# Loads of an attention stage issued one stage earlier, and another order of work between turns in a rotary attention stage

### What does this kernel compute?

```python
x = x + _L1_ffn_ref(_layernorm(x, axis=-1), L1_ffn_w12, L1_ffn_w3, L1_ffn_gate_w)
x = x + _L2_xattn_ref(_layernorm(x, axis=-1), ctx_1024, ctx_1024, L2_xattn_Wq, ...)
...
x = x + _L3_xattn_ref(ctx_1024, _layernorm(x, axis=-1), L3_xattn_gamma_x, ...)

def _L2_xattn_ref(query, key, value, Wq, bq, Wk, bk, Wv, bv):
    q = query @ Wq + bq
    k = key @ Wk + bk
    v = value @ Wv + bv
    scores = jnp.einsum('bse,bte->bst', q, k) / inv_scale
    attn = jax.nn.softmax(scores, axis=-1)
    return jnp.einsum('bst,bte->bse', attn, v)

def _L3_xattn_ref(x, latents, gamma_x, beta_x, gamma_l, beta_l, Wq, Wkv, Wo):
    xn, ln = layer_norm(x, gamma_x, beta_x), layer_norm(latents, gamma_l, beta_l)
    q = (ln @ Wq).reshape(b, m, h, d)
    k_x, v_x = split(xn @ Wkv)
    k_x = rope_rotate_k(k_x)
    k, v = concat([k_x, k_l]), concat([v_x, v_l])
    attn = jax.nn.softmax(jnp.einsum('bhid,bhjd->bhij', q * scale, k), axis=-1)
    return jnp.einsum('bhij,bhjd->bhid', attn, v).reshape(b, m, INNER) @ Wo
```

### What was edited?

Weights, biases and the first two pairs of context of the single-head stage get tensors that are also alive during the feed-forward stage in front, whose DMA queue issues their loads behind its own. Tensors and semaphores shared in this way are released behind the single-head stage, with a clear and a barrier of their own. The single-head stage turns the first pair's context ahead of its own normalised rows, through three other banks (two of the scores', one of the sums'), and ScalarE alone copies the eight chunks out. In the rotary stage, a quad that follows a filled "between" job projects first and turns probabilities afterwards; the sums of a slot are split otherwise about the between job; and the placing of new queries (four copies) and the rounding of the sequence's own keys move on ScalarE behind the next quad's probability copy.

```diff
--- before.py
+++ after.py
     NC = len(CHUNKS)
     HALVES = [(0, 2 * BANK), (2 * BANK, KEYS - 2 * BANK)]
     QUADS = [list(range(q, min(q + 4, KT))) for q in range(0, KT, 4)]
-    PIECES = [[range(0, 2), range(2, 4), range(4, 6), range(6, 7)], [range(7, 9), range(9, 11), range(11, 13), range(13, KT)]]
+
+    HALF = KT // 2
+    SPLIT = {0: ((2, 0), (1, 1), (2, 0), (1, 0)), 1: ((2, 0), (1, 1), (2, 0), (1, 0)),
+             2: ((2, 0), (1, 1), (2, 0), (1, 0)), 3: ((2, 0), (2, 0), (1, 1), (1, 0))}
     LAST = BATCHES // 2 - 1
...
 
-            def sum_context(pair, parity, group, part, piece, turned, tiles=slice(None)):
+            def sum_context(pair, parity, group, tiles, turned):
 
                 b = pair * 2 + parity
-                if part == 0 and piece == 0 and tiles.start is None:
+                if tiles.start == 0:
                     pe.wait_ge(a_free, turned)
                     pe.wait_ge(rows_ready, b + 1)
                     pe.wait_ge(own_loaded[parity], 16 * (pair + 1))
                     if b or group:
                         pe.wait_ge(sums_kept, b * GROUPS + group)
-                for k in PIECES[part][piece][tiles]:
+                for k in tiles:
                     n = tile_of_keys[k][1]
                     mm = nc.tensor.matmul(sums[:, 0:GCOLS], rows[0:n, parity, k, :], probT[0:n, group, k, :],
                                           start=(k == 0), stop=(k == KT - 1))
-                if part == 1 and piece == len(PIECES[1]) - 1 and tiles.start is None:
+                if tiles.stop == KT:
                     mm.then_inc(sums_done, 1)
 
...
                     turns, projects = not (first and t == 0), not (last and t == R - 1)
                     scores(pair, parity, t, first and t == 0)
                     back, group, part = sums_of_slot(t)
+                    tile = part * HALF
                     for j in range(len(QUADS)):
+                        sums, between = not (first and back), BETWEEN[t].get(j)
+                        ahead, behind = SPLIT[t][j]
+
+                        if projects and j - 1 in BETWEEN[t]:
+                            project(*following(pair, parity, t), j)
                         if turns:
                             turn_probs(*preceding(pair, parity, t), j)
-                        if projects:
+                        if projects and j - 1 not in BETWEEN[t]:
                             project(*following(pair, parity, t), j)
                         if first and t == 0 and j < len(LATE):
                             late(j)
-                        sums, between = not (first and back), BETWEEN[t].get(j)
-
                         if sums:
-                            sum_context(*(before if back else (pair, parity)), group, part, j, turned, slice(None, 1))
+                            sum_context(*(before if back else (pair, parity)), group, range(tile, tile + ahead), turned)
                         if between == "queries":
                             if parity == 1 and not last:
                                 make_queries(pair + 1)
...
                                 output(pair - 1)
                         elif between is not None and not last:
                             turn_context(*after, between)
-                        if sums:
-                            sum_context(*(before if back else (pair, parity)), group, part, j, turned, slice(1, None))
+                        if sums and behind:
+                            sum_context(*(before if back else (pair, parity)), group, range(tile + ahead, tile + ahead + behind), turned)
+                        tile += ahead + behind
                     if t % 2 == 0:
                         turned = lane["A"].count()
 
...
                 act.drain()
                 nc.scalar.copy(keys_hi[:, parity, c0:c0 + n], turned[:, c % 2, 0:n]).then_inc(keys_rounded, 1)
 
-            def keep_queries(pair):
-
+            def take_queries():
                 emptied(nc.scalar.copy(asked[:], take()[:]))
+
+            def place_queries(pair):
+
                 act.drain()
                 for q in range(4):
                     part = slice(32 * q, 32 * q + 32)
...
                     for j in range(len(QUADS)):
                         if turns:
                             keep_probs(preceding(pair, parity, t)[2], j)
+                        if BETWEEN[t].get(j - 1) == "queries" and not last:
+                            if parity == 1:
+                                place_queries(pair + 1)
+                            keep_own(*after)
                         if j == 0:
                             exps(pair, parity, t)
                         if first and t == 0 and j < len(LATE):
...
                         between = BETWEEN[t].get(j)
                         if between == "queries":
                             if parity == 1 and not last:
-                                keep_queries(pair + 1)
-                            if not last:
-                                keep_own(*after)
+                                take_queries()
                         elif between == "output":
                             if parity == 0 and pair:
                                 keep_output(pair - 1)
...
 
         @block.sync
         def _(sp):
...
             def during(pair, parity):
 
                 sp.wait_ge(rows_ready, pair + 1)
-                load_staged(pair + 2, parity)
-
-            for dst, src in ((wq, "Wq"), (wk, "Wk"), (wv, "Wv")):
-                sp.dma_start(dst[:], w[src]).then_inc(w_loaded, 16)
-            with nc.allow_non_contiguous_dma("bias column"):
-                sp.dma_start(bq[:], column(w["bq"])).then_inc(w_loaded, 16)
-            load_staged(0, 0)
-            sp.dma_start(bv_rows[:], w["bv"].partition_broadcast(P)).then_inc(bias_loaded, 16)
-            load_staged(1, 1)
+                opening.load_staged(sp, pair + 2, parity)
+
             during(0, 0)
             with sp.Fori(0, (PAIRS - 2) // 2 - 1) as j:
                 during(2 * j + 1, 1)
                 during(2 * j + 2, 0)
             during(PAIRS - 3, 1)
 
-        LOADS = 4
 
         @block.tensor
         def _(pe):
             lane = lanes()
 
-            pe.wait_ge(w_loaded, 16 * LOADS)
+            pe.wait_ge(w_loaded, opening.W_LOADS)
             for n, source in enumerate((wq, wk)):
                 turn = nc.tensor.transpose(score[:, n * P:(n + 1) * P], source[:], core.ident[:])
             turn.then_inc(w_turned, 1)
+
+            def first_context(n):
+
+                h, c = ALL_CTX[n]
+                if n >= len(first_banks):
+                    pe.wait_ge(first_kept, n - len(first_banks) + 1)
+                bank = first_banks[n % len(first_banks)]
+                c0, size_of = CHUNKS[c]
+                for k in range(c0 // P, -(-(c0 + size_of) // P)):
+                    size = tile_of_keys[k][1]
+                    turn = nc.tensor.transpose(bank[:, k * P - c0:k * P - c0 + size], staged[0:size, 0, h, k, :],
+                                               core.ident[0:size, 0:size])
+                turn.then_inc(first_full, 1)
+
+            pe.wait_ge(staged_loaded[0], 64)
+            for n in range(len(ALL_CTX)):
+                first_context(n)
             turn_tiles_pe(nc, pe, core.ident[:], y[:], lane_bank[0:2], y_ready, 1, y_turned, by_halves=True)
             pe.wait_ge(w_kept, 1)
             nc.tensor.matmul(score[:, BANK:BANK + D], wT[:, 0, :], wT[:, 1, :], start=True, stop=True)
...
 
-            turn_context(0, 0, ALL_CTX)
             make_queries(0)
+            pe.wait_ge(first_kept, len(ALL_CTX))
             emptied()
             step(0, 0, 0, 0, first=True)
             with pe.Fori(0, (PAIRS - 2) // 2) as j:
...
         @block.scalar
         def _(act):
             lane = lanes()
+
+            def keep_first(n):
+
+                h, c = ALL_CTX[n]
+                c0, size = CHUNKS[c]
+                act.wait_ge(first_full, n + 1)
+                nc.scalar.copy(keysT[:, h, c0:c0 + size], first_banks[n % len(first_banks)][:, 0:size]).then_inc(first_kept, 1)
+
+            keep_first(0)
             normalize_halves_act(nc, act, core.eps(EPS_5), TILES, square, stats, var_ready, std_ready, 0)
+            for n in range(1, len(ALL_CTX) - 2):
+                keep_first(n)
             act.wait_ge(w_turned, 1)
             nc.scalar.copy(wT[:].rearrange("p n d -> p (n d)"), score[:, 0:2 * P]).then_inc(w_kept, 1)
+            for n in range(len(ALL_CTX) - 2, len(ALL_CTX)):
+                keep_first(n)
             keep_turned_act(nc, act, yT, lane_bank[0:2], y_turned, 1, yT_kept)
             act.wait_ge(w_turned, 2)
             nc.scalar.copy(fold_qk[:], score[:, BANK:BANK + D])
...
-            act.wait_ge(w_loaded, 16 * LOADS)
-            keep_context(ACT_CTX)
             keep_queries()
...
 
             def copy_rows(pair, parity):
 
-                if isinstance(pair, int) and pair < 2:
```

(78 more changed lines are left out.)

6 lines of the change are left out of this document (removed).

### What did one profiled run look like?

The page is one execution under the profiler, slowest core; times in us unless marked ns, Lnnn a source line. Parts: engine busy times, 40 slices in busy tenths (PEclk is TensorE's granted clock), DMA queues, the critical chain, the costliest instruction groups (busy, mean ns, idle before and its releaser), DMA issues. The chain is left out here.

```text
span 2899.4 us, 43919 instructions
## 1 busy us (share of the span) xinstructions
PE 2575.8 (89%) x16307; PEld 2149.0 (74%) x16307; DVE 1792.9 (62%) x3737; ACT 1632.2 (56%) x2861; POOL 1403.3 (48%) x1112
## 2 busy tenths in 40 slices
PE   5999998687999999999958795878999999999767
PEld 4899988476999999999957564775666676666546
DVE  7888874545555555545535446437888888888262
ACT  4888884335666666666623343325666666665332
POOL 1787774112666666666600260206566665665040
PEclk9999999788999999999978897888999999999775
DMA  3323321013111111110001240211000000000000
GB/s 109 104 75 99 105 59 36 14 30 87 35 35 35 35 29 41 29 42 24 12 8 42 72 114 16 59 32 58 13 24 13 24 21 16 24 13 1 25 1 15
DMA packets 222574, 117.83 MB, mean 41 GB/s; under 512 B 21368, under 2 KB 217632, under 8 KB 222368
## 3 DMA queue, kind: packets, MB, share of 16 engines
q1 hardware_dynamic: 222368, 115.11, 14.4%
HBM read 100.39 MB, written 13.64 MB: 39 GB/s over the span
## 5 line engine op out<-in xcount | busy, mean ns | idle before, releaser
L846 POOL TENSOR_TENSOR L_xattn_held<-L_xattn_held,L_xattn_shift 128x512 f32<-128x512 f32 (+1 forms) x613 | 762.8, 1290 | 296.5 <-ACT L_xattn_shift L766 296.4
L564 PEld LDWEIGHTS L_xattn_acc<-L_xattn_rows,L_xattn_held 128*128 128x128 f32 (+2 forms) x5120 | 618.4, 192 | 34.8 <-DVE L_xattn_mixed L949 9.2
L564 PE MATMUL L_xattn_acc<-L_xattn_rows,L_xattn_held 128*128 128x129 f32 (+2 forms) x5120 | 627.9, 275 | 5.6 <-DVE L_xattn_mixed L949 5.6
L970 DVE TENSOR_TENSOR L_xattn_running<-L_xattn_ring,L_xattn_running 128x512 f32<-128x512 f32 (+1 forms) x384 | 264.2, 688 | 268.7 <-PE L_xattn_ring L546 257.0
L1600 POOL TENSOR_TENSOR L_xattn_projected<-L_xattn_along,L_xattn_crossed 128x512 f32<-128x512 f32 (+1 forms) x256 | 271.6, 1072 | 280.9 <-DVE L_xattn_crossed L1667 279.1
L756 ACT ACTIVATE L_xattn_held<-L_xattn_held 128x512 f32<-128x512 f32 (+2 forms) x640 | 400.4, 631 | 0.2
L749 ACT COPY L_xattn_held<-L_xattn_ring 128x512 f32<-128x512 f32 (+1 forms) x416 | 243.3, 585 | 227.9 <-DVE L_xattn_running L970 193.3
L544 PE MATMUL L_xattn_ring<-L_xattn_queries_hi,L_xattn_keys_hi 128*128 128x512 f32 (+2 forms) x640 | 281.7, 440 | 3.4 <-DVE L_xattn_keys_lo L874 2.0
L546 PE MATMUL L_xattn_ring<-L_xattn_queries_hi,L_xattn_keys_lo 128*128 128x512 f32 (+2 forms) x640 | 254.0, 397 | 0.0
L545 PE MATMUL L_xattn_ring<-L_xattn_queries_lo,L_xattn_keys_hi 128*128 128x512 f32 (+2 forms) x640 | 253.6, 396 | 0.0
L1316 PE MATMUL L_xattn_sums<-L_xattn_probT,L_xattn_rows 128*128 128x256 f32 (+2 forms) x896 | 249.7, 386 | 0.6 <-ACT L_xattn_mixed L1492 0.6
(11 more groups left out here) (575 smaller groups left out, 4866.6 us busy)
## 6 DMA issues: line engine op xcount, KB each, us to landing
L_xattn_raw<-in_ctx SPq DMA_DIRECT2D x16, 768.0 KB
context_normalised<-L_xattn_fresh SPq DMA_DIRECT2D x16, 768.0 KB
L_xattn_rows<-context_normalised SPq DMA_DIRECT2D x16, 768.0 KB
L_xattn_fresh<-in_ctx SPq DMA_DIRECT2D x16, 768.0 KB
L_xattn_rows<-in_ctx SPq DMA_DIRECT2D x16, 768.0 KB
L_xattn_staged<-in_ctx SPq DMA_DIRECT2D x16, 768.0 KB
L_xattn_xhat<-context_normalised SPq DMA_DIRECT2D x16, 768.0 KB
L_ffn_w<-in_L_ffn_W SPq DMA_DIRECT2D x2, 896.0 KB, 5.4
```

The source lines that it names most:

```text
L564: mm = nc.tensor.matmul(acc[:, c // 2, c % 2 * WIDE:(c % 2 + 1) * WIDE], held[0:n, u % 2, k, c * P:(c + 1) * P], rows[0:n, b % 2, k, :], s ...
L846: nc.gpsimd.tensor_tensor(tile, tile, shift[0:keys_of_tile[k]], ALU.subtract).then_inc(shifted, 1)
L970: seen = nc.vector.tensor_tensor(most, bank, most, ALU.max)
```

### What were the times without the change?

| | |
|---|---|
| time before, median of 3 runs | 2897.18 us (2894.28 to 2900.27) |
| profiled execution, its own time | 2901.51 us |
| span of the profiled execution | 2899.4 us |
| mean granted TensorE clock | 0.933 |
| busy in the span: PE, DVE, ACT, POOL | 2575.8, 1792.9, 1632.2, 1403.3 us |
| rotary stage, 2030 to 2640 us: PE, DVE, ACT, POOL busy | 583.11, 503.50, 391.07, 380.33 us of 610 |
| granted TensorE clock there | 1.00 |
| opening of the single-head stage, 1625 to 1650 us: PE, DVE, ACT busy | 11.76, 11.38, 6.46 us of 25 |
| granted TensorE clock there | 0.80 |

### What was predicted before the run?

TensorE was taken to bound the rotary stage (busy 583 of 610 us), and loads to hold up the single-head opening. Terms: 5.5 + 9 + 6 = 20.5, less 2, is 18.5 us, giving 2878.5 us, range 2866 to 2890.

### Did it help?

Run time went down by 1.0%.

| | before | after |
|---|---|---|
| time, median of 4 runs taken in turn | 2898.72 us (2894.28 to 2902.74) | 2869.68 us (2866.59 to 2870.86) |
| ratio, 95% interval | | 0.9899 (0.9881 to 0.9916) |
| span of the profiled execution | 2899.4 us | 2868.1 us |
| mean granted TensorE clock | 0.933 | 0.934 |
| busy in the span: PE, DVE, ACT, POOL | 2575.8, 1792.9, 1632.2, 1403.3 us | 2561.4, 1788.1, 1633.5, 1403.8 us |

The kernel became 29 us faster. A stage's length in the table runs from one stage's last update of the latents to the next one's. Of the 31.3 us between the two spans, 23.4 lie in the rotary stage and 7.5 in the single-head stage; the other stages sum to 0.4.

What follows compares the result with a forecast made beforehand.

Steps and rivals of the forecast that it cites:

- Opening: Second single-head stage: first scores 10.5 us into it instead of 16.9, 6.5 us less; net 5.5 after the added barrier.
- The extra barrier: Opening of the second single-head stage: the added barrier takes back some 1 us of the 6.5 us.
- Waits behind turned context: Rotary stage: TensorE's idle time before turning probabilities, behind copies of turned context; projections fill it, 9 of 14.9 us saved.
- Queries: Rotary stage: 2.50 us of query placing, seven times, moves behind the awaited probability copy; saves 6 of 12.7 us.
- The key chain: Rotary stage: for the key chain of VectorE and GpSimd, 2 us taken off the summed gain of 20.5 us.
- The other side: Rotary stage: new order only exchanges waits, costing 45 us against 33 gained, about 2909 us; slower 0.04.

Runs made afterwards that it cites:

- the one with three sums between turns: The change with query copies spread, and three sums instead of one projection behind the first context turn in slots with turned context; 2877.36 us (0.9923).

### Why was the prediction right?

The forecast was a gain of 18.5 us, to 2878.5 us; it came to 29 us, to 2869.68 us. The direction and the causes were right, and the sizes were too small, the rotary stage's above all: 13 us net were forecast there and 23.4 came. The range held since its lower end lay 12.5 us below its middle.

**The main cause.** In the rotary stage, which TensorE bounds, one PSUM bank passes between turns of probabilities, turns of context and new queries, and ScalarE must empty it each time. Projecting first behind such a job, and placing queries behind the next probability copy, gives that hand-over other work to hide under. The stage fell from 778.2 to 754.8 us, 23.4 of the 29 us; with the new rotary stage alone the kernel took 2871.81 us beside 2901.42. Per middle pair of sequences the new order with the new split of the sums saves 1.8 us (91.3 to 89.5), the placing another 1.0 (to 88.5).

**Opening: 5.5 us net forecast, 7.5 us found in the stage, 5.7 in a second trace.** The forecast had the first scores at 10.5 us into the stage, with ScalarE's copies, table load and folding 8 to 10 us in a row; they came at 9.21 us instead of 16.88. TensorE started to turn 0.28 us into the stage, so ScalarE copied from 1.32 us on, beside the normalising of the rows. That 9.21 is below the forecast goes with the clock: the granted clock was 0.86 in the stage's first 12 us, and in the second trace of this kernel, at 0.63, the first scores came at 11.04 us. Over seven traces of the new opening they came at 9.2 us with 0.86, at 10.1 with 0.72 and at 11.0 to 11.1 with 0.63. With the early loads alone and the old turning order they came at 13.49 us (clock 0.57). So the loads are worth 3.4 us and the turning order 2.4 to 4.3, less at a like clock. The extra barrier, counted as 1 us without a row for it, cost about 0.4: the next stage's first instruction came 2.43 us behind the start of the last update instead of 2.06.

**Waits behind turned context: 9 us forecast.** By TensorE's matmul rows it is 8.0 (14.9 to 6.9). By slots, the time from the start of one tile's scores to the next tile's, new order and split are worth 1.8 us in a pair, some 13 us over the stage. This is the mis-sized term, and the failing step was to price the waits by matmul rows: a matmul's modelled end covers part of the wait behind it. The row of one sum lasts 0.38 us, and where nothing is waited for the next matmul starts 0.22 us after its start, so a wait behind a sum is shown 0.16 us too short. The Trainium skill, "Perfetto Trace Analysis", section "Tensor Engine Instruction (MATMUL, LD_WEIGHTS)", says that the profiler estimates a matmul's end from its size and does not observe it; this trace agrees (0.38 us of row, 0.22 us until the next start). In a middle pair, at the full clock throughout, the 2.8 us saved are 1.5 us of idle time and 1.4 of "busy" time, with no work removed. Over the stage the idle rows of these waits fell by 11.2 us, the busy time of its 3508 matmuls by 13.0 (718.92 to 705.91, some 3.7 of it in the first pair, where the clock differs too), the weight-load waits by 25.3 (71.3 to 46.0), the stage by 23.4.

**Queries: 6 of 12.7 us forecast, for placing them behind the next probability copy.** That move alone saved 1.14 us in a pair (slots 12.67 to 11.34 and 11.90 to 12.09), 8 us over seven pairs, and the kernel took 2892.51 us with it. The delay of the normalising, the reason for counting half, is real but smaller: TensorE's wait for normalised probabilities rose from 1.7 to 6.9 us. With three of the four copies moved to the sequence's last slot that cost goes too, and the kernel takes 2861.95 us.

**The key chain: 2 us taken off for VectorE and GpSimd, which make the next tile's keys, none found.** TensorE's wait for projected keys is 8.3 us before and 8.5 after, 19 times each. The chain does stand close behind: with the projections moved behind the next turn in the slots with turned context, the wait rose to 14.7 us and the time from 2861.95 to 2877.36 us, and pieces of GpSimd's context work between key additions cost 10 us.

**Not in the forecast: the clock.** The first pair of the rotary stage gained 2.4 us more than a middle one (5.2 against 2.8). Windows of the first pair (PE, PEld, DVE, ACT, POOL busy, granted clock, DMA share, GB/s), before:

```profile
2002.00:2010.00 8.00, 7.46 (x19) 4.34 (x20) 4.33 (x9) 3.81 (x8) 4.82 (x7) 0.57 0.00 0
```

and at the same place after:

```profile
1994.00:2002.00 8.00, 7.55 (x35) 5.17 (x36) 7.13 (x13) 5.54 (x10) 7.15 (x7) 1.00 0.00 1
```

At a clock of 0.57, between the levels of 1.2 and 2.4 GHz, TensorE is as busy and has 19 matmuls instead of 35 in the window. The stage begins with a slow stretch in every kernel; the kernels with the old order of TensorE (also with only the placing moved) have this further one in the first pair, those with a projection first do not, but for the one with three sums between turns. That is one trace a kernel, and what brings the clock down there was not tested. A middle pair's gain of 2.8 us in the first seven pairs, 1.0 in the last and these 2.4 make 23.1 of the stage's 23.4 us.

**The other side, 2909 us if the order only exchanged waits.** It did not: context turns now wait 45 times for probability copies, but 0.31 us each (14.1 us by weight loads), against 0.61 us, 60 times, behind turned context before. That it could have is seen in the split of the sums alone, 2908.73 us: with one sum fewer between two turns and no projection in its place the wait behind turned context rose from 14.9 to 26.0 us.

**Open.** The two halves of the change, each alone, gain 8.1 and 29.6 us by medians, 6 to 9 us more than both together. The intervals (5.2 to 11.0 and 27.6 to 35.7 us for the halves, 24.3 to 34.5 and 26.4 to 35.1 for the whole) leave room for a plain sum, and the traced stages show no excess. How much of the opening's gain is the clock's is also open.

### What carries over to other kernels?

Where one PSUM bank is handed between producers on TensorE, count the work that stands between two fills, and price the hand-over by the time from one slot's start to the next. The idle time ahead of matmuls showed half of it here, the waits of the weight loads a quarter too much (1.5 and 3.5 us for a pair that fell by 2.8). Put the independent matmuls behind the fill whose copy is awaited, and let the emptying engine do everything that nobody waits for after the copy that somebody does, spread over slots where it has time. Check the chain that feeds the next slot before moving its start: here a projection could go ahead, but not back.

### What did the runs show of the hardware?

- TensorE's clock fell behind waits far shorter than a slot. With the new order but the old placing, a wait of 1.56 us ahead of the last turn of a slot was followed, in 3 of 6 middle pairs, by a granted clock of 0.57 (between the levels of 1.2 and 2.4 GHz), and eight score matmuls took 4.66 us instead of 2.97; with a wait of 1.12 to 1.40 us in that place, in the kernel before, no middle pair showed it. Waits of 1.84 and 1.86 us there passed without a fall, so the length of the wait alone does not decide. The Trainium skill, "TensorE: Matmul & The Clock Gate", section "A second HAM failure mode: psum-queue depth-cycling", says of one measured kernel that frequent short idles between groups of matmuls made the clock swing between its two levels; these rows agree in so far as the clock fell behind short waits.
- Loads of the next stage's weights and context behind a feed-forward's own loads cost that stage nothing in five of the eight traces that have them: 109.6 to 109.9 us, against 109.5 to 109.8 in the six without. In the other three it took 110.9 to 111.0 us; TensorE's waits are alike there, and a stretch at the lower clock early in the stage lasts 6.83 us instead of 3.41.
- On GpSimd a 128x1664 multiply or add took 3.75 us whole and, in four pieces, about 1.0 us for each of three of 128x384 and 1.27 us for one of 128x512, some 0.5 us more in all. What the cutting cost here was mostly the place, between additions of 1.27 us that VectorE's pace of 2.07 us a chunk leaves only 0.8 us between.
